# Eight unread multiplies ahead of a turn in stage p2, and a one-column Sigmoid behind the third root, in a fused convolution and triangle kernel

## The diff under test

Before the turn of unit 23 in p2 (step u = 21 of the loop), TensorE multiplies the identity by itself eight times into bank 7, which no one reads in that stage. In triangle one, ScalarE follows the third root with a Sigmoid of the one-column `eps`, written to a column of `x_mv`, whose values are no longer in use.

```diff
@@ block.tensor, second half of p2
                 keep_clock(5, 7)
 
                 for u in range(half, UNITS_SET):
+                    if u == half + 5:
+
+                        keep_clock(8, 7)
                     turn(u + 2)
                     if u < half + 2:
 
@@ block.scalar, triangle one
                     if g == ROOT_3_AFTER:
                         act.wait_ge(s3_var, 1)
                         act.activation(rstd_3, rstd_3, ACT.Sqrt, bias=eps, scale=1.0 / C).then_inc(s3_root, 1)
+
+                        act.activation(x_mv[:, 0:1], eps, ACT.Sigmoid)
                     if g in TURN_AFTER:
                         copy_turned(Z13 * UNITS_SET + TURN_AFTER.index(g))
```

## The program it belongs to

```python
x = x + L0_conv(group_norm(x))            # 4x4 windows, one 16x16 matrix
z1 = group_norm(x)
a, b_, c = ln(z1), ln(z2), ln(z3)         # over 64 channels, pixels last
z12 = (a @ l1 + b1) * sigmoid(a @ g1 + ...)
z13 = (a @ l2 + b2) * sigmoid(a @ g2 + ...)
p2  = (b_ @ l3 + b3) * sigmoid(b_ @ g3 + ...)
p3  = (c @ l4 + b4) * sigmoid(c @ g4 + ...)
t1 = einsum('bikc,bkjc->bijc', p2, z12)   # triangle one
t2 = einsum('bikc,bjkc->bjic', p3, z13)   # triangle two
z  = sigmoid(a @ g5 + ...) * (ln(t1 + t2) @ l5 + b5)
x  = x + elu(z)
```

## Baseline

| | before |
|---|---|
| time, median of 3 runs | 460.85 us (459.95 to 461.39) |
| the profiled execution | 463.07 us, span of the slowest core 461.3 us |
| spans of the 8 cores | 452.2 to 461.3 us |
| mean granted clock, cores | 0.956 to 0.985 |
| PE busy in the span | 398.1 us (86%) |
| DVE, ACT, POOL busy | 372.9, 266.7, 287.4 us |
| ACT_TABLE_LOAD of ScalarE | 1.28 us each |

### Its profile

How to read it: one execution, slowest core, us unless ns; L and a number is a source line. 1 busy time by engine, 2 the same in 40 slices (tenths; PEclk the granted TensorE clock), 3 DMA queues, 4 the chain that set the end, 5 groups by cost and what they waited for, 6 DMA issues and landing times.

```text
span 461.3 us, 10413 instructions; the slowest of 8 cores (452.2 to 461.3 us)
## 1 busy us (share of the span) xinstructions
PE 398.1 (86%) x3860; PEld 323.4 (70%) x3860; DVE 372.9 (81%) x940; ACT 266.7 (58%) x547; POOL 287.4 (62%) x247
## 2 busy tenths in 40 slices
PE   0687778995999879999999799898899998997993
PEld 0266558542355667778787699897798888997892
DVE  2899997895999753758877889189899997699795
ACT  0145754362556484677777535586577776234795
POOL 0599794240544739979950048057999990793496
PEclk9998699897999897999999999999899999999998
DMA  7999994179485443368677690176554423704975
GB/s 209 326 336 335 329 341 146 55 180 357 154 285 201 161 185 143 128 210 301 220 215 235 178 265 6 49 152 168 183 185 185 185 94 69 207 1 129 234 247 214
DMA packets 51817, 89.97 MB, mean 195 GB/s; under 512 B 35124, under 2 KB 35510, under 8 KB 45112
## 3 DMA queue, kind: packets, MB, share of 16 engines
q1 hardware_dynamic: 44856, 72.54, 50.4%
q10 hardware_dynamic: 6912, 16.78, 10.2%
HBM read 68.34 MB, written 20.97 MB: 194 GB/s over the span
## 4 chain that ended last, share of the span: by engine, by line
PE 53%; DVE 15%; DMA 8%; ACT 5%; issue 5%; POOL 3%; POOLq 0%; ACTq 0%; DVEq 0%
PE ps L641 16%; PE ps L666 12%; DVE arena L978 9%; PE ps L656 8%; PE ps L615 5%; PE ps L625 5%; DMA arena<-x 3%; PE ps L718 3%; POOL arena L588 2%; DMA arena<-z 2%; DMA arena<-x_cols 2%; DMA x_rows<-arena 1%; PE ps L784 1%; DVE arena L1052 1%; ACT arena L814 1%
## 5 line engine op out<-in xcount | busy, mean ns | idle before, releaser
L517 POOL TENSOR_TENSOR arena<-arena 128x512 f32<-128x512 f32 x126 | 156.0, 1257 | 131.2 <-DVE arena L996 67.5
L641 PE MATMUL ps<-arena 64*128 64x128 f32 x1536 | 118.2, 295 | 5.1 <-issue 2.5
L641 PEld LDWEIGHTS ps<-arena 64*128 64x128 f32 x1536 | 102.0, 200 | 12.0 <-issue 9.7
L822 ACT ACTIVATE arena<-ps 128x512 f32<-128x512 f32 x96 | 57.4, 598 | 52.7 <-PE ps L641 32.1
L814 ACT ACTIVATE arena<-ps 128x512 f32<-128x512 f32 x128 | 76.1, 597 | 4.0 <-PE ps L615 2.2
L1029 DVE TENSOR_TENSOR arena<-arena 128x512 f32<-128x512 f32 x73 | 72.4, 1001 | 4.9 <-POOL arena L517 4.8
L1047 DVE TENSOR_TENSOR arena<-ps,arena 128x512 f32<-128x512 f32 x76 | 51.7, 682 | 24.1 <-ACT arena L822 24.0
L718 PE MATMUL ps<-arena 128*128 128x512 f32 x128 | 59.6, 615 | 6.3 <-ACT arena L884 6.3
L978 DVE BATCH_NORM_STATS2 arena<-arena 128x6 f32<-128x128 f32 x256 | 53.6, 280 | 11.8 <-DMA arena<-z 11.7
L520 POOL TENSOR_TENSOR arena<-arena 128x512 f32<-128x512 f32 x55 | 59.2, 1077 | 4.3
L666 PE MATMUL ps<-arena 128*128 128x128 f32 x512 | 58.2, 276 | 2.5 <-DVE arena L1047 1.4
(11 more groups left out here) (126 smaller groups left out, 467.1 us busy)
## 6 DMA issues: line engine op xcount, KB each, us to landing
arena<-z SPq DMA_DIRECT2D x24, 1024.0 KB, 6.6
arena<-x SPq DMA_DIRECT2D x16, 1024.0 KB, 22.4
arena<-x_cols SPq DMA_DIRECT2D x12, 1024.0 KB, 6.0
x_cols<-arena ACTq DMA_DIRECT2D x16, 512.0 KB, 3.5
x_rows<-arena ACTq DMA_DIRECT2D x16, 256.0 KB, 3.9
sg_d<-arena ACTq DMA_DIRECT2D x16, 256.0 KB, 5.0
arena<-x_rows SPq DMA_DIRECT2D x4, 1024.0 KB, 7.2
arena<-x_cols SPq DMA_DIRECT2D x16, 256.0 KB, 6.9
```

The source lines that it names most:

```text
L517: pool.tensor_tensor(x, x, factor_ap(unit, shift_p, shift_3, shift_x), ALU.add).then_inc(shifted, 1)
L641: ins = pe.matmul(o, x, w, start=True, stop=True)
L822: act.activation(dst, src, ACT.Sigmoid).then_inc(sig, 1)
```

## Expected

It took TensorE to set the pace, or be released last, at both places, with mostly TensorE-bound work behind the pause. Terms 1.9 + 0.9 = 2.8 us off 460.85 gave 458.0 us, range 456.0 to 460.4.

## On the chip

Change in run time: -0.82%.

| | after |
|---|---|
| time, median of 15 runs | 457.63 us (454.89 to 461.56) |
| before, beside it, median of 15 | 460.32 us |
| ratio to before | 0.9918, 95% interval 0.9889 to 0.9947 |
| span of the slowest core in the profile | 453.7 us (cores 449.4 to 453.7) |
| mean granted clock, cores | 0.977 to 0.989 |

By the ratio the kernel is faster by 0.8%, which is 3.8 us of 460 (2.4 to 5.1 by the interval); the two medians differ by 2.7 us.

A forecast was written before the change was run, and what follows sets the result against it.

The forecast's parts named there:

- The clock falls in the pause, and the multiplies keep it: Around the second norm's root: a shorter TensorE pause keeps the clock, saving 2.3 us, about 1.4 on some cores; counted 1.9.
- The multiplies are hidden: Before the pause at the second root: eight multiplies cost 1.1 us, hidden as the Sigmoid starts later; idle shrinks to 1.5.
- The gain passes through z12: Behind the second root's pause: work is mostly TensorE-bound, so most of the saving, 1.3 to 2.3 us, should reach the end.
- The table load moves into triangle one for nothing: Triangle one: the added Sigmoid moves the 1.28 us table load there, where ScalarE idles about 1.2 us per group.
- The Sigmoid is worth 0.9 us: Start of z13: first real Sigmoid at 295.6 instead of 296.59, the waiting turn about 1.0 us earlier; counted 0.9 us.
- The way to the other side: Second root: clock falls anyway, saving nothing or costing 1.1 us; with a repeated table load, 462.0 us; chance of slower 0.03.
- The sum: Whole kernel: 1.9 us from the kept clock plus 0.9 from the moved table load, 2.8 us off 460.85.

## Review

### Why the prediction was right, and which terms were off

The main cause: TensorE's clock no longer falls in the pause around the second norm's root (a Sqrt on ScalarE), in the second half of stage p2. Before, TensorE sat idle 2.62 us in front of a turn (a unit's transposes), and up to 0.85 us again behind it. The granted clock was 0.50 (1.2 GHz) afterwards; on four of the eight cores, core 4 among them, it had fallen by the end of that turn, on the other four by the projection behind it. One or two projections of 2.08 us and turns of 1.1 us then stood where 1.16 and 0.66 us are the measures at 2.4 GHz. With the change the granted clock stayed at 1.00 there on core 4, and the projection behind the pause took 1.16 us on all eight cores. In every run, on every core, the stretch from the root's table load to the first projection of z12, the next stage, took 27.60 us where the clock held. Without added multiplies it took 28.99 to 30.49 us on all 16 profiled cores (before, and with the Sigmoid alone). With eight multiplies it took 27.60 us on 22 of 24 cores: on 14 of 16 with them in front of the turn, as in the change, and on all eight with them behind the projection that follows, where they delay no work in front of the pause. With three multiplies it took 27.60 us on one of eight. And with the eight multiplies alone the whole kernel had 0.9938 of its time before (0.9898 to 0.9977), 458.51 us against 461.33. The Trainium skill, page "TensorE: Matmul & The Clock Gate", section "What's actually happening", puts it as "the default state is throttled, and activity releases the throttle"; the traces here agree, with useless multiplies as the activity.

Point by point:

- **The clock falls in the pause, and the multiplies keep it.** Forecast: 2.3 us saved on cores with two slow projections, 1.4 on the others, counted as 1.9. Measured: 2.1 us by the mean of the cores (29.70 to 27.60), 2.35 by the median. Right in mechanism, and close in size.
- **The multiplies are hidden.** Right, but their size was wrong: I took 1.1 us for the eight, from a turn, which has four transposes in 0.55 us. They took 1.9 us. A float32 multiply leaves two records here and a transpose one, and 16 records of the added multiplies stand in the trace. So the idle time in front of the turn fell to 0.92 us on core 4 (on the others to between 0 and 0.92), not to 1.5. Still they are hidden, since the projection behind the pause waits for VectorE's gate: it starts 5.93 to 5.94 us after the root's load on every core of every kernel, before and after. This mis-sized term did no harm. Whether 1.1 us of work would have kept the clock was not run; with the 0.8 us of three multiplies it fell on seven of eight cores. That the eight were enough is therefore in part luck: the forecast reckoned with a longer idle time than the one that kept the clock.
- **The gain passes through z12.** Right: z12 takes 65.78 us before and 65.83 after, and starts 2.35 us nearer the root.
- **The table load moves into triangle one for nothing.** Right: ScalarE waits for TensorE again 2.2 us after the moved load has ended, and triangle one takes 30.03 us in both. The Trainium skill, page "ScalarE: Activation LUTs", section "What ACT_TABLE_LOAD costs", gives 1283 ns for the load and the trace agrees (1.28 us); it adds about 1380 ns of drain at every switch, and of that the trace shows nothing: in triangle one a copy ends at 268.49, the load runs from 268.51 for 1.28 us, and the Sqrt starts at 269.80.
- **The Sigmoid is worth 0.9 us.** Forecast: without a table load in front of the first Sigmoid of z13, a turn that waited 0.98 us comes 1.0 us earlier, and 0.9 us of that counts. Right at the start of z13: that wait is gone on all 32 profiled cores with the Sigmoid, and the eighth projection comes 0.95 us earlier. The next load of `x_cols` moves with it, as assumed: on cores 0, 3 and 5 it is issued 7.8 us after triangle one instead of 8.7. From the end of triangle one to the start of triangle two 0.8 us is left by medians, 97.02 us over the 16 cores without the Sigmoid and 96.22 over the 32 cores with it, but single cores lie from 95.1 to 100.4 us. The time with the Sigmoid alone, 0.9966 (0.9927 to 1.0005) of before, does not show it. That these 0.8 us reach the end is likely, and not shown by the time.
- **The way to the other side.** I named a clock that falls all the same, with the multiplies as a cost of 1.1 us: 462.0 us. It did fall on 2 of the 24 cores with eight multiplies, where the stretch took 29.16 us, against 29.00 to 30.32 us before. The multiplies themselves cost nothing even there: the projection behind the pause starts 5.94 us after the root's load, as before.
- **The sum.** 2.8 us forecast; the two stretches give 2.1 + 0.6 us by the means of the cores in the two profiles, and 2.35 + 0.86 by their medians; the timed medians differ by 2.7 us, and the timed ratio gives 3.8 us, with 2.4 to 5.1 as its interval. All agree within it. What of the time is more than the stretches is not told apart from noise here.

### What to carry to other kernels

Where TensorE pauses and the next work is bound by TensorE, price the slow work behind the pause, not the pause: here the pause itself stayed, and 2.1 us of slow work behind it went away. Multiplies into an unread bank are free as long as what follows waits for another engine; here a float32 multiply of 128 by 128 took 0.24 us, against 0.14 for a transpose. Try the number, since three kept the clock on one core of eight and eight on 22 of 24. A switch of ScalarE's table belongs in a stretch where ScalarE waits for TensorE; a one-column call of the next function puts it there. Here that made a turn come 0.95 us earlier, while its worth at the end of the kernel is not shown by the time.

### What the runs showed of the hardware beyond that

The clock can fall inside a single idle stretch of 2.62 us. Before, on core 4, TensorE stopped at 169.50 and began its turn at 172.12, and its granted clock was 0.99 from 170 to 172 and 0.50 from 172 to 173.

The clock can fall with the same waits on one core and hold on another: with the multiplies alone, waits of 0.92 and 0.84 us behind the 1.9 us of multiplies kept the clock on six cores and lost it on two. And it comes back at a point that differs by core: before, three cores had one slow projection and 29.0 to 29.1 us for the stretch, and five had two and 29.9 to 30.3 us, for the same instructions.

The clock falls in z13 too, where no one filled the pauses. With the multiplies alone, on core 7 TensorE waited 3.03 us for VectorE, and the projection behind it was slow:

```profile
305.63 10.78 POOL L517 TENSOR_TENSOR arena<-arena 128x512 f32<-128x512 f32 x8 [4.11 <-DMA arena<-x_cols]
306.71 1.52 DVE L1032 TENSOR_TENSOR arena<-arena 128x512 f32<-128x512 f32 x1 [2.83 <-POOL arena L517]
...
308.98 2.03 PE L641 MATMUL ps<-arena 64*128 64x128 f32 x16 [3.03 <-DVE arena L1050]
...
311.15 1.79 PE L641 MATMUL ps<-arena 64*128 64x128 f32 x16
```

The granted clock was 0.63 from 308 to 312. That core needed 100.41 us between the triangles, the longest of all 48 profiled and 3.4 us over the median of the cores without the Sigmoid. The clock is the smaller part of that: the slow projection and the one behind it, of 1.79 us, make 1.5 us over two of 1.16. The wait itself goes back to a load: GpSimd stood 4.11 us until its part of `x_cols` had landed, and VectorE behind it.
